# A four-layer graph network on one core: node stages spread over steps, ScalarE's node work behind its copies, group bounds spread by TensorE

**Profiler page.** One profiled execution on the slowest core, in us unless ns is written; L12 is line 12 of the kernel. 1 busy time (PEld: TensorE's weight loads), 2 busy tenths in 40 slices (PEclk: granted clock), 3 DMA queues, 4 the chain that ended last, 5 costly groups with the idle time before them and its releaser, 6 DMA issues. The chain is left out here.

```text
span 8243.8 us, 223867 instructions
## 1 busy us (share of the span) xinstructions
PE 5014.5 (61%) x26302; PEld 4022.0 (49%) x26302; DVE 4543.0 (55%) x26676; ACT 4855.7 (59%) x34797; POOL 6008.7 (73%) x6357
## 2 busy tenths in 40 slices
PE   6888888888443443443433443344358888888888
PEld 5777677767333333333333333333346566565565
DVE  5555555556555555655544444444466666666565
ACT  5666666665555555555555555555556666666665
POOL 6777777775677777777677777777757777777775
PEclk9999999999999999999999999999999999998998
DMA  3222222221333333333211111111124444444443
GB/s 85 55 56 55 55 55 56 55 55 46 84 83 85 84 82 85 85 82 85 68 41 42 41 41 41 42 41 41 42 77 122 119 119 119 116 121 117 117 117 99
DMA packets 540945, 621.30 MB, mean 75 GB/s; under 512 B 249848, under 2 KB 425721, under 8 KB 539257
## 3 DMA queue, kind: packets, MB, share of 16 engines
q0 software_dynamic: 199680, 307.11, 16.9%
q1 hardware_dynamic: 339665, 296.85, 12.4%
q10 hardware_dynamic: 112, 4.92, 0.3%
HBM read 583.67 MB, written 24.58 MB: 74 GB/s over the span
## 5 line engine op out<-in xcount | busy, mean ns | idle before, releaser
L854 ACT ACTIVATE cols<-nodes_b 96x1 f32 x16640 | 1994.6, 194 | 1015.6 <-issue 962.7
L854 ACT ACTIVATE cols<-nodes_a 96x1 f32 x16640 | 1991.3, 194 | 965.2 <-issue 959.2
L605 PE MATMUL ps<-hot,msg 128*96 128x64 f32 x9984 | 1616.3, 331 | 1105.7 <-DVE nodes_b L1039 531.3
L605 PEld LDWEIGHTS ps<-hot,msg 128*96 128x96 f32 x9984 | 1497.2, 240 | 1517.9 <-issue 845.7
L532 POOL DMA_INDIRECT gat<-tab_a,idx x1560 | 1478.2, 948 | 561.2 <-issue 448.7
L532 POOL DMA_INDIRECT gat<-tab_h,idx x1560 | 1518.6, 973 | 485.6 <-issue 474.2
L532 POOL DMA_INDIRECT gat<-in_x,idx x1560 | 1473.3, 944 | 499.6 <-issue 463.0
L532 POOL DMA_INDIRECT gat<-tab_x,idx x1560 | 1473.7, 945 | 498.6 <-issue 473.6
L1014 DVE COPY cols<-nodes_b 96x1 f32 x9984 | 1203.3, 150 | 1055.0 <-issue 1054.2
L1014 DVE COPY cols<-nodes_a 96x1 f32 x9984 | 1202.2, 150 | 774.5 <-issue 774.0
L605 PE MATMUL ps<-hot,gat 128*96 128x64 f32 x3328 | 633.1, 372 | 1104.9 <-DMA gat<-tab_x,idx 690.5
(11 more groups left out here) (128 smaller groups left out, 3866.0 us busy)
## 6 DMA issues: line engine op xcount, KB each, us to landing
attr<-in_attr SPq DMA_DIRECT2D x832, 192.0 KB
drow<-in_dst_rows SPq DMA_DIRECT2D x832, 64.0 KB
attr<-in_attr0T SPq DMA_DIRECT2D x416, 64.0 KB
gat<-in_x,idx POOLq DMA_INDIRECT x1560
gat<-tab_h,idx POOLq DMA_INDIRECT x1560
gat<-tab_x,idx POOLq DMA_INDIRECT x1560
gat<-tab_a,idx POOLq DMA_INDIRECT x1560
bwin<-tab_b SPq DMA_DIRECT2D x832, 24.0 KB
```

Of the source, the lines that this page charges most:

```text
L605: mm = pe.matmul(ps[b][0:D, 0:WIN], lhs[:, j * D:(j + 1) * D], hot[:, g.slot(4), j * WIN:(j + 1) * WIN], start=(j == 0), stop=(j == J - 1))
L854: ins = act.activation(cols[0:D, column(place):column(place) + 1], XT[l][:, bass.ds(node, 1)], ACT.Identity)
```

**Starting point.**

| what | before |
|---|---|
| median of three runs | 8237.96 us |
| the profiled execution's own time | 8245.59 us |
| its span in the profile | 8243.8 us |
| busy: PE, DVE, ACT, POOL | 5014.5 (61%), 4543.0 (55%), 4855.7 (59%), 6008.7 us (73%) |
| indirect gathers, POOL | 4 x 1560, 944 to 973 ns each |
| DMA rate in 30:35, 35:40, 40:45, 45:50 us | 173, 211, 154, 10 GB/s |
| PE busy and granted clock in 4200:6100 us (layer 2) | 763.74 of 1900 us, 1.00 |
| ACT waits for the variance (L830) in 6240:8200 us | 83.9 us, 22 times, at most 3.9 |
| PE busy and granted clock in 6230:8150 us (layer 3) | 1576.16 of 1920 us, 0.91 |

**Reference program.**

```python
def layer0(x):   # edge_attr_32; batch norm over all nodes
    msg = relu(x[src] + edge_attr_32 @ We + be)
    h = x + segment_sum(msg, dst)
    h = relu(h @ W1 + b1) @ W2 + b2
    return relu((h - mean(h, 0)) * rsqrt(var(h, 0) + 1e-5) * gamma + beta)
def layer1(x):   # exact gelu
    z = x + segment_sum(gelu(x @ W_pre + b_pre)[src] * edge_attr_96, dst)
    return z + gelu(gelu(z @ W1 + b1) @ W2 + b2)
def layer2(x):   # batch norm again
    h = segment_sum(x[src], dst) + (1 + eps) * x
    h = relu(h @ W1 + b1) @ W2 + b2
    return relu((h - mean(h, 0)) * rsqrt(var(h, 0) + 1e-5) * gamma + beta)
def layer3(x):   # edge_attr_96 is the drop mask
    e = relu(concat([x[src], x[dst]], -1) @ Wm1 + bm1) @ Wm2 + bm2
    m = segment_sum(e * edge_attr_96, dst)
    return relu(concat([x, m], -1) @ Wu1 + bu1) @ Wu2 + bu2
for layer in (layer0, layer1, layer2, layer3):
    x = layernorm(x + layer(x))
```

**Change tried.** In layers 0 and 2, `due` gives the first product and activation, the second product and activation, and the statistics (`bn_stats`) a step each: 0, 1 and 2. In all layers ScalarE calls `mlp_chunk` at the end of its step, behind `write_rows` and `copy_columns`. The bounds no longer go through DRAM: TensorE multiplies them with the identity, broadcast over 128 columns, and VectorE copies the result out of PSUM. The first attribute loads then follow the bounds' calculation directly.

```diff
@@ -111,7 +111,7 @@
 def due(l, stage, own):
 
 
-    return stage is None or stage == (own if l in (1, 3) else 0)
+    return stage is None or stage == own
 
 
 def edges_copied(position, lap, first, last):
@@ -408,15 +406,8 @@
             sp.dma_start(w[:, 0:half], a["weights"][:, 0:half]).then_inc(stored[0], 16)
             sp.dma_start(w[:, half:WCOLS], a["weights"][:, half:WCOLS]).then_inc(stored[1], 16)
 
+            sp.wait_ge(dst_loaded, 32)
             sp.wait_ge(bounds_found, 2)
-            sp.dma_start(bounds_dram[0:1, :].rearrange("a (p k) -> (a p) k", k=4), lo[0:GP, :]
-                         ).then_inc(bounds_stored, 16)
-            sp.dma_start(bounds_dram[1:2, :].rearrange("a (p k) -> (a p) k", k=4), span[0:GP, :]
-                         ).then_inc(bounds_stored, 16)
-            sp.wait_ge(bounds_stored, 32)
-            sp.dma_start(first_bc[:, :], bounds_dram[0:1, :].to_broadcast([P, G])).then_inc(bounds_loaded, 16)
-            sp.dma_start(spans, bounds_dram[1:2, :]).then_inc(bounds_loaded, 16)
-
             for g in range(SLOTS):
                 load_attributes(0, Step(g), True)
 
@@ -662,8 +653,15 @@
                                    start=True, stop=True)
                 mm.then_inc(cols_used, 1)
 
+            pe.wait_ge(pool_consts, 9)
+            pe.wait_ge(bounds_found, 2)
+
+            for k in range(4):
+                at = slice(k * GP, (k + 1) * GP)
+                pe.matmul(ps[0][:, at], lo[0:GP, k:k + 1].to_broadcast([GP, P]), ident[0:GP, 0:GP], start=True, stop=True)
+                mm = pe.matmul(ps[1][0:1, at], span[0:GP, k:k + 1], ident[0:GP, 0:GP], start=True, stop=True)
+            mm.then_inc(bounds_spread, 1)
             pe.wait_ge(prep_done, 1)
-            pe.wait_ge(pool_consts, 9)
             general = is_general(pe)
             for l in range(4):
                 lag = [1, 0, 0, 3][l]
@@ -895,12 +893,12 @@
                             act.wait_ge(pre_ready, g.value(1, SLOTS + 1))
                             act.activation(hid[0:D, b, :].rearrange("d (h e) -> d h e", h=2), pre[0:D, :, 0:GE // 2],
                                            ACT.Relu, bias=wt("bm1")).then_inc(hid_ready, 1)
-                        if c:
-                            mlp_chunk(l, c, stage)
                         if g.within(G) and g.slot(LAP) == LAP - AHEAD:
                             write_rows(l, g)
                         if g.back(-AHEAD).within(G):
                             copy_columns(l, g.back(-AHEAD))
+                        if c:
+                            mlp_chunk(l, c, stage)
                 with act.Else():
                     if l == 3:
                         with act.Fori(0, G) as i:
@@ -961,8 +959,12 @@
             dve.memset(hid[D:D + 1, :, :], 1.0)
             dve.memset(cols[D:D + 1, :], 1.0)
             link(dve.memset(AGG[0][:, NP:NP + WIN], 0.0))
-            dve.wait_ge(bounds_loaded, 32)
+            dve.wait_ge(bounds_spread, 1)
             dve.wait_ge(pool_consts, 9)
+            dve.tensor_copy(spans.rearrange("a (n k) -> a k n", k=4),
+                            ps[1][0:1, 0:G].rearrange("a (k n) -> a k n", k=4))
+            link(dve.tensor_copy(first_bc[:, :].rearrange("p (n k) -> p k n", k=4),
+                                 ps[0][:, 0:G].rearrange("p (k n) -> p k n", k=4)))
             link(dve.tensor_tensor(rel[:, :].rearrange("p (g j) -> p g j", j=J),
                                    dst_cols_tmp.rearrange("p (g j) -> p g j", j=J),
                                    first_bc[:, :].unsqueeze(2).to_broadcast([P, G, J]), ALU.subtract))
@@ -1092,7 +1094,7 @@
 
                     dve.wait_ge(window_added, added(l, c))
                     dve.tensor_tensor(hx, XT[l][:, chunk], AGG[l][:, chunk], ALU.add).then_inc(hx_ready, 1)
-                if l in n_tab and due(l, stage, 0):
+                if l in n_tab and due(l, stage, 2):
                     dve.wait_ge(u_ready, c.value(1, l * NCH + PRIME + 1))
                     dve.bn_stats(bn[:, bass.ds(c.value(6), 6)], AGG[l][:, bass.ds(c.value(CA), CA)]
                                  ).then_inc(u_final, 1)
```

More of the change, by code:

```diff
@@ L151, in build @@
         tab_b3 = nc.dram_tensor("tab_b3", (NP, D), F32, kind="Internal").ap()
-        bounds_dram = nc.dram_tensor("bounds_dram", (2, G), F32, kind="Internal").ap()
         nodes_a = sb("nodes_a", [D, NP + WIN])
@@ L239, in build @@
         bounds_found = sem("bounds_found")
-        bounds_stored = sem("bounds_stored")
-        bounds_loaded = sem("bounds_loaded")
+        bounds_spread = sem("bounds_spread")
         pool_consts = sem("pool_consts")
```

**Effect.** New time over old: 0.9875, so faster.

The change takes the kernel from 8237.27 us (median of 4) to 8137.99 us (median of 4, 8134.29 to 8139.23). The medians lie 99 us apart. The ratio worked out from the single runs is 0.9875, with a 95% interval of 0.9864 to 0.9887, which is 93 to 112 us. The profiled execution took 8137.76 us; its span is 8135.8 us, against 8243.8 before.

The account below looks back on a forecast made before the run. POOL's indirect gathers were taken to bound three of four layers, while in layer 3 POOL waits for PE. From 8238 us, 65 for layer 3 and 8 for the start came off, giving 8165 us, range 8125 to 8210.

Parts of the forecast that it names:

- ScalarE's stall ahead of its copies: Layer 3, each lap: ACT stands 3.13 us for the first node product; copies first bring the save about 3 us earlier.
- the forecast of 65 us: Layer 3: about 3 us over 24 laps is 72 us; 65 us taken of POOL's 97.1 us wait for PE.
- a new limit in VectorE or the clock: Layer 3: a new limit in DVE or the clock may eat part of the gain; 65 us taken.
- The slack from covering ScalarE's wait for the variance: Layer 3, later in the lap: copies also cover ACT's 3.8 us variance wait (83.9 in 22), adding some slack.
- Spreading the stages of layers 0 and 2 for 0 us: Layers 0 and 2: spreading removes only idle time of PE, ACT and DVE that the eight slots already hide: 0 us.
- its strongest way to a slower kernel: Layer 3's next step: PE waits for hidden_t, some 2 us in 24 laps, about 8280 us; chance of slower 0.03.
- The start: Kernel start: PE spreads the bounds earlier, then x's load decides at 41 to 43 us; about 8 us off POOL's stall.

**Why the prediction was right, and which of its steps were not.**

**The cause of the gain lies in layer 3, in ScalarE's stall ahead of its copies: held.** POOL's gathers set the pace of all layers. In layers 1 and 2 they ran without waiting already before the change; in layer 3 POOL waited for TensorE. The prediction traced this to ScalarE standing 3.13 us for the first node product ahead of its copies, which delays the save of the copied columns, then VectorE's next copies, then TensorE. After the change TensorE waits 2.00 us there instead of 5.16, and the gathers of layer 3 take 1955.0 us instead of 2029.5. With only the two node activations of layer 3 moved behind the copies, and nothing else, the kernel had a ratio of 0.9894 to the one before: 88 us. That is the main cause. No run separates the first of the two activations from the second.

**Its size: the forecast of 65 us was too low, and the working behind it came near by luck.** The prediction counted 3 us in each of 24 laps, 72 us, and took 65 of a wait of 97.1 us, for fear of a new limit in VectorE or the clock. The profile shows other terms. POOL waited in 17 laps only: in the first eight laps of layer 3 it ran at its own rate, 60 gathers in 74.9 to 75.4 us, while ScalarE's saves already came 78.5 to 80.1 us apart from the second on, so the eight slots filled up; from there on the same 60 gathers took 78.7 to 83.2 us. So a lap was some 4 us too long, not 3, and the 97.1 us hold many ordinary gaps of 0.3 us; beyond these there were 76.3 us to gain. More of each lap went away than the 3.16 us by which TensorE's stall behind the save shrank: after the change all laps take POOL's 75.0 to 75.8 us. The feared limit did not come (the granted clock was 0.92 in layer 3, 0.91 before). 74.5 us were gained in the gathers, and 8.1 behind the last one, a term that was left out: TensorE is less far behind POOL then, and starts the first product of the node step 6.6 us after the last gather instead of 14.4.

**The slack from covering ScalarE's wait for the variance: wrong.** The prediction held that the copies also hide this wait, 3.8 us in a lap, and add some slack. With only that wait moved behind the copies the kernel took 8256.94 us against 8257.51. ScalarE's wait shrank from about 84 to 8.6 us, but the next step of TensorE grew by what the one before had lost (5.7 and 8.9 us instead of 7.25 and 7.26). VectorE keeps the same 9.0 us step with its stop of 3.8 us at the end of each lap, and TensorE waits for it either way.

**Spreading the stages of layers 0 and 2 for 0 us: right alone, wrong beside the order.** Alone it had a ratio of 0.9997. But the new order on ScalarE without the spread stages loses 40 to 44 us in layer 0 (about 30 in the gathers, 12 behind), since with all stages in one step TensorE waits for the activation behind ScalarE's copies: 3.7 us per lap instead of 0.8. The order alone had a ratio of 0.9951, the order with the spread stages 0.9903. The prediction named this very wait as its strongest way to a slower kernel, but placed it in layer 3, where the product and its activation have steps of their own; it belonged to layer 0, and the spread stages are what keeps it away. The two omissions cancel, so the sum did not show them: here too the forecast was lucky.

**The start: the mechanism held, x came sooner.** Predicted were x at 41 to 43 us and 8 us gained. x was there at 37.9 us, although the attribute loads shared the queues; POOL went on 10.4 us earlier. With only the bounds spread by TensorE the ratio was 0.9979, 17 us (interval 9 to 25; the medians differ by 14). The 11 us of layer 0 lie in it. Why x came sooner was not tested.

**Layer 1: not foreseen, and not shown to be the change's.** Its gathers took 1976.8 us instead of 1993.7 in the profiled executions, though POOL never waited. This is single gathers taking longer, as the last section tells. An obvious rival is the chip: the kernel before itself differs by 35 us between two chips (8257.51 and 8222.91 us), and the four edited kernels profiled on the first have 1993.6 to 2005.7 us in layer 1, the two on the second 1971.7 and 1976.7. No profile of the kernel before is recorded as taken on either, so what of the 17 us belongs to the change stays open.

In sum the prediction had 73 us and the medians 99. By the profiles, about 10 more came from layer 3's gathers, 8 from behind them and 4 from layer 0, and layer 2 lost 3; that makes 91. The rest of some 8 us is not assigned.

**What to carry to other kernels.**

Where one engine sets the pace and the others hide behind a ring of buffers, look for the step at which the pacing engine waits, and shorten the chain that leads to that step; a longer idle time a few steps further on can be worth nothing, as another stall catches it. Put an engine's work that waits for others behind the work that it can do at once, but only if nobody waits for its result within the same step: here the same move gave 75 us in layer 3's gathers and cost 40 to 44 in layer 0, until product, activation and statistics had steps of their own. A total of waits does not say what can be gained: take the ordinary gap off each, and count the laps in which the pacing engine really waits, as a ring of buffers hides the first ones. A change that gives nothing alone can be what makes another one pay, so test the pair too before leaving it out.

**What the runs showed of the hardware that was not expected.**

Some indirect gathers of layer 1 take about 1.3 us instead of 0.94. Gathers over 1.1 us add 43.8 us to layer 1 in the kernel before and 24.5 after the change, but 1.3 to 4.1 us to layer 0 and 1.3 to 2.6 to layer 3 in these two. In 2110:3100 us before the change 53 of 776 gathers took over 1.15 us, and for 47 of them VectorE's multiply of gathered rows and attributes had begun 0.04 to 0.25 us earlier. The other six had one of VectorE's two additions of node tiles begun 0.14 to 0.32 us ahead. The timeline of the kernel before shows a long one behind the multiply, an ordinary one, and a long one behind an addition:

```profile
2104.84 0.55 DVE L1175 TENSOR_TENSOR msg<-gat,attr 128x384 f32<-128x384 f32 x1
2104.93 1.27 POOL L532 DMA_INDIRECT gat<-tab_h,idx  x1 [0.30 <-issue]
...
2109.00 0.94 POOL L532 DMA_INDIRECT gat<-tab_h,idx  x1 [0.30 <-issue]
2109.03 0.56 DVE L1175 TENSOR_TENSOR msg<-gat,attr 128x384 f32<-128x384 f32 x1
...
2470.91 0.69 DVE L1106 TENSOR_TENSOR buf_a<-buf_a,buf_b 96x512 f32<-96x512 f32 x1
2471.05 1.36 POOL L532 DMA_INDIRECT gat<-tab_h,idx  x1 [0.30 <-issue]
```

The multiply that starts just ahead of a gather goes with 0.33 us more; the one that starts just behind it goes with none. The lengthening follows the time that VectorE's instruction still had to run when the gather began. In all of layer 1 before the change, gathers that began with 0.20 to 0.25 us of the multiply still to run took 1.03 us (21 of them), with 0.30 to 0.35 us 1.13 (16), with 0.40 to 0.45 us 1.24 (15), and with 0.50 to 0.55 us 1.33 (27).

What marks these instructions is that both operands are in SBUF. The multiplies of layers 0 and 3 take one operand from PSUM. Of the gathers that began at least 0.04 us after such a multiply's start and 0.33 us before its end, none of 98 in layer 0 and none of 68 in layer 3 was long before the change; of those behind layer 1's multiply 93 of 102 were, behind its additions 12 of 12, and behind layer 3's addition, which has both operands in SBUF, 6 of 6.

How often the two meet depends on where a kernel's phases fall (after the change 31 of 782 gathers in that stretch were long, 18 with such a multiply ahead and 13 with an addition). In the profiles of the eight kernels layer 1 differs by up to 34 us, and whether the edit or the chip moves the phases was not separated. The Trainium skill, in "SBUF — State Buffer", section "Who interferes with whom", says that a VectorE instruction with two SBUF inputs contends with a GpSimd instruction that reads SBUF, and that whichever starts first makes the other wait. The counts above agree with that where VectorE's instruction starts first. Where the gather starts first they show next to no wait: the 72 multiplies that began less than 0.1 us behind a gather in layer 1 before the change took 0.57 us on average, those begun later in a gather 0.55 to 0.56. No run here moved the multiply to test it.
